# Feed-forward tiles laid as one stream over all chunks of a fused recurrent and feed-forward block

**Trace summary.** The page is one execution under the profiler, slowest core; times in us unless marked ns, Lnnn a source line. Parts: engine busy times, 40 slices in busy tenths (PEclk is TensorE's granted clock), DMA queues, the critical chain, the costliest instruction groups (busy, mean ns, idle before and its releaser), DMA issues.

```text
span 3494.0 us, 28214 instructions
## 1 busy us (share of the span) xinstructions
PE 3324.9 (95%) x8600; PEld 1633.4 (47%) x8600; DVE 3005.5 (86%) x2464; ACT 1905.0 (55%) x3668; POOL 554.8 (16%) x707
## 2 busy tenths in 40 slices
PE   8999899799899999999989999999999999997978
PEld 3334344354345545554434545554444555544436
DVE  3259999889868999888977999989898898889995
ACT  2267664556656544456746655455775644444442
POOL 0001111112111111121212111112222111112221
PEclk9999999899999999999999999999999999998989
DMA  3256676888768777887868777789788877888887
GB/s 128 84 175 171 186 180 181 209 210 200 212 155 254 191 196 201 235 205 201 210 177 225 208 189 204 205 228 220 192 193 206 238 210 188 202 235 190 204 212 203
DMA packets 257814, 691.13 MB, mean 198 GB/s; under 512 B 34432, under 2 KB 89728, under 8 KB 253568
## 3 DMA queue, kind: packets, MB, share of 16 engines
q0 software_dynamic: 86896, 278.96, 40.4%
q1 hardware_dynamic: 147152, 341.16, 29.6%
q10 hardware_dynamic: 23616, 69.22, 5.5%
HBM read 389.35 MB, written 105.12 MB: 142 GB/s over the span
## 4 chain that ended last, share of the span: by engine, by line
PE 74%; DVE 13%; issue 7%; DMA 5%; ACT 1%; SPq 0%; DVEq 0%; POOL 0%; ACTq 0%; POOLq 0%
PE pm L418 60%; PE p_out L418 9%; DVE work L853 5%; DMA work<-work 3%; DVE work L842 3%; PE p_st L478 2%; PE p_ssm L465 1%; DVE work L861 1%; DMA wts<-in_w_g 1%; DVE ut L922 1%; DVE work L898 1%; ACT decay L586 0%; DVE yin L904 0%; PE p_ssm L441 0%; PE p_st L418 0%
## 5 line engine op out<-in xcount | busy, mean ns | idle before, releaser
L418 PE MATMUL pm<-xn,wts 128*128 128x512 f32 x4096 | 1802.5, 599 | 67.8 <-DMA wts<-in_w_g 42.0
L418 PEld LDWEIGHTS pm<-xn,wts 128*128 128x128 f32 x4096 | 782.3, 192 | 1060.4 <-issue 1051.5
L853 DVE TENSOR_TENSOR_SCAN work<-decay,work 128x1028 f32<-128x1028 f32 x512 | 1162.4, 2291 | 24.7 <-ACT decay L586 15.8
L586 ACT ACTIVATE decay<-unit,aneg 128x256 f32<-128x256 f32 x2048 | 865.3, 496 | 303.7 <-DVE work L853 300.6
L418 PE MATMUL pm<-hid,wts 128*128 128x512 f32 x2048 | 900.6, 598 | 50.9 <-ACT hid L660 48.1
L418 PEld LDWEIGHTS pm<-hid,wts 128*128 128x128 f32 x2048 | 391.2, 192 | 544.8 <-issue 494.0
L861 DVE TENSOR_TENSOR work<-work,cbc 128x2048 f32<-128x2048 f32 x256 | 587.0, 2293 | 36.9 <-DMA cbc<-bc_d 10.3
L842 DVE TENSOR_TENSOR work<-bbc,dtu 128x2048 f32<-128x2048 f32 x256 | 585.8, 2288 | 5.0 <-DMA work<-work 0.6
L1020 POOL DMA_DIRECT2D work<-work x255 | 225.2, 883 | 1747.8 <-DVE carry L863 1723.6
L418 PE MATMUL p_out<-yin,wts 128*128 128x256 f32 x1824 | 410.6, 382 | 7.1 <-issue 7.1
L418 PEld LDWEIGHTS p_out<-yin,wts 128*128 128x128 f32 x1824 | 348.5, 192 | 88.8 <-issue 44.0
(11 more groups left out here) (102 smaller groups left out, 1698.6 us busy)
## 6 DMA issues: line engine op xcount, KB each, us to landing
work<-work POOLq DMA_DIRECT2D x382, 514.0 KB, 5.9
wts<-in_w SPq DMA_DIRECT2D x256, 512.0 KB, 4.7
wts<-in_w_o SPq DMA_DIRECT2D x128, 512.0 KB, 4.5
unit<-spill SPq DMA_DIRECT2D x128, 384.0 KB, 6.0
wts<-in_w_x SPq DMA_DIRECT2D x64, 512.0 KB, 4.4
wts<-in_w_g SPq DMA_DIRECT2D x64, 512.0 KB, 4.5
g_d<-stage POOLq DMA_DIRECT2D x128, 256.0 KB, 7.2
spill<-ut ACTq DMA_DIRECT2D x76, 256.0 KB, 2.6
```

The lines of the kernel that those rows point to most:

```text
L418: mm = pe.matmul(out, lhsT=wts[:, n % NW, k], rhs=rhs[:, k], start=start and k == 0, stop=stop and k == 7)
L586: ins = act.activation(decay[:, block_no % 2, n, 1:], unit[:, U % NU, 0], ACT.Exp, scale=aneg[:, a:a + 1])
L853: dve.tensor_tensor_scan(flat, decay[:, n % 2].rearrange("p n t -> p (n t)"), flat, 0.0, ALU.mult, ALU.add).then_inc(decay_free, 1)
```

**Old kernel.**

| | before |
|---|---|
| time, median of 3 | 3491.71 us (3488.3 to 3493.53) |
| profiled execution | 3496.26 us, span 3494.0 us |
| TensorE (PE) busy | 3324.9 us, 95% |
| VectorE (DVE) busy | 3005.5 us, 86% |
| ScalarE (ACT) busy | 1905.0 us, 55% |
| granted TensorE clock, mean | 0.976 |
| DMA | 691.13 MB, mean 198 GB/s |

**Reference program.**

```python
xn = layernorm(x)
# state-space block
x1, gate = split(xn @ W_in.T)                  # 2 x 2048
u = silu(causal_conv4(x1) + conv_b)
ts, Bm, Cm = rms(split(u @ W_x.T, (64, 16, 16)))
dt = softplus(ts @ W_dt.T + b_dt)
state = state * exp(dt * A) + (dt * u) * Bm    # scan over the tokens
y = (sum_n(state * Cm) + u * D) * silu(gate)
s = y @ W_out.T
# feed-forward
g = silu(gelu(xn @ inter_w + inter_b) @ output_w + output_b)
out = x + s * g
```

**Modification.** A table gives the number of feed-forward tiles of each step. The tiles of all chunks are numbered as one stream, so that a half-chunk may end a chunk's feed-forward early or late, and work of two chunks can stand in one half-chunk. The lists of tiles put the other kinds where the stream turns from the first layer to the second, and the points at which ScalarE empties the banks are chosen anew. The input chunk after next is fetched by ScalarE's queue in step 6 of the second half; the copy for the residual is fetched after the steps.

```diff
@@ -51,48 +51,67 @@
-def ffn_tiles(h):
-
-    if h // 2 == NCH - 1:
-        return [4] * NI
-    return [2] * 6 + [4] * 2 if h % 2 == 0 else [6] * 6 + [4] * 2
+
+FFN = [[3, 3, 3, 4, 3, 3, 4, 5],
+       [6, 5, 6, 5, 6, 6, 2, 3],
+       [2, 1, 2, 2, 2, 1, 4, 4],
+       [6, 6, 6, 6, 5, 6, 2, 2],
+       [2, 2, 2, 1, 2, 2, 4, 3],
+       [6, 6, 5, 6, 6, 5, 4, 4],
+       [3, 3, 3, 4, 3, 3, 5, 5],
+       [6, 5, 5, 6, 5, 5, 6, 5]]
+CHUNK_F = 2 * FT
+assert sum(map(sum, FFN)) == NCH * CHUNK_F
+
+
+def first_layer(f):
+    return f % 16 < 8
 
 
 def step_tiles(h, i):
 
     c, half = h // 2, h % 2
-    f0 = sum(ffn_tiles(h)[:i]) + half * sum(ffn_tiles(h - 1))
-    f = [("f", f0 + n) for n in range(ffn_tiles(h)[i])]
+    f0 = sum(map(sum, FFN[:h])) + sum(FFN[h][:i])
+    f = [("f", f0 + n) for n in range(FFN[h][i])]
     x, g = [("x", k) for k in range(2)], [("g", k) for k in range(2)]
     out = [("out", k) for k in range(2)] if h > 0 else []
+
+    turns = [n for n in range(1, len(f)) if f[n][1] % 16 == 8]
     if c == NCH - 1:
-        return f[:3] + g + f[3:] + out if half == 0 and i < 6 else f + out
+        n = turns[0] if turns else 3
+        if half == 0 and i < 6:
+            return f[:n] + g + f[n:] + out
+        return f[:n] + out + f[n:] if turns else f + out
     if half == 0:
         if i == 0:
             return g + x + f + out
-        return x + f[:1] + g + f[1:] + out if i < 6 else x + f + out
-    if i < 6:
-        n = {0: 4, 3: 2}.get(i, 3)
-        return f[:n] + out + f[n:]
-    return g + f + out
+        if i < 6:
+            n = turns[0] if turns else max(1, len(f) - 1)
+            return x + f[:n] + g + f[n:] + out
+        return f[:turns[0]] + x + f[turns[0]:] + out if turns else x + f + out
+    if i >= 6:
+        return g + f + out
+    return f[:turns[0]] + out + f[turns[0]:] if turns else f + out
 
 
 def evictions(h, i):
 
-    points = {1: [], 2: [], 3: [], 4: []}
-    n = 0
-    for kind, k in step_tiles(h, i):
-        if (kind, k) == ("out", 0):
-            continue
-        point = [1, 2, 2, 3, 3, 4, 4, 4][n]
-        if h // 2 < NCH - 1:
-            if h % 2 == 1 and i == 3 and n == 1:
-                point = 1
-            if h % 2 == 0 and i == 0 and n == 3:
-                point = 2
-        points[point].append((h, i, kind, k))
-        n += 1
-    return points
+    tiles = [tile for tile in step_tiles(h, i) if tile != ("out", 0)]
+    points = [[1, 2, 2, 3, 3, 4, 4, 4, 4][n] for n in range(len(tiles))]
+    for n, (kind, k) in enumerate(tiles):
+        if kind == "f" and k % 16 == 7:
+            points[n] = [1, 1, 2, 2, 3, 3, 4, 4, 4][n]
+        if kind == "g" and h % 2 == 0 and i > 0:
+            points[n] = 3
+        if kind in "gx" and h % 2 == 0 and i == 0 and h // 2 < NCH - 1:
+            points[n] = 1 if n == 0 else 2
+        if kind == "g" and h == NH - 2:
+            points[n] = 3
+        if kind == "x" or (h, i) == (NH - 1, NI - 1):
+            points[n] = min(points[n], 2 if kind == "x" else 3)
+    for n in range(len(tiles) - 1, 0, -1):
+        points[n - 1] = min(points[n - 1], points[n])
+    return {point: [(h, i, *tile) for tile, its in zip(tiles, points) if its == point] for point in (1, 2, 3, 4)}
 
 
...
-F_KEY = {(key_[0] // 2, key_[3]): key_ for key_ in M_NO if key_[2:3] == ("f",)}
+F_KEY = {key_[3]: key_ for key_ in M_NO if key_[2:3] == ("f",)}
+
+assert all(F_KEY[c_ * CHUNK_F + CHUNK_F - 9][:2] < (2 * c_ + 1, 6) for c_ in range(NCH - 2))
+assert all(F_KEY[c_ * CHUNK_F][0] >= 2 * c_ - 1 + (c_ > 1) for c_ in range(NCH))
+assert all(F_KEY[c_ * CHUNK_F + CHUNK_F - 1][0] < 2 * c_ + 3 for c_ in range(NCH - 1))
...
-                    if half == 1 and i == 5:
-
-                        sp.wait_ge(product_done, max(done((h, i, kind, k)) for kind, k in step_tiles(h, i) if kind == "f"))
-                        if c + 2 < NCH:
-                            x_chunk(c + 2)
-                        elif c == NCH - 1:
-                            sp.dma_start(resid[:, :, :], xT[:, :, toks(c)].rearrange("k p t -> p k t")).then_inc(resid_in, 16)
+            sp.wait_ge(product_done, done(F_KEY[NCH * CHUNK_F - 9]))
+            sp.dma_start(resid[:, :, :], xT[:, :, toks(NCH - 1)].rearrange("k p t -> p k t")).then_inc(resid_in, 16)
...
-                        elif kind == "f" and k % 16 < 8:
-                            bank_product(key, xn[c % 2])
+                        elif kind == "f" and first_layer(k):
+                            pe.wait_ge(xn_ready, k // CHUNK_F + 1)
+                            bank_product(key, xn[k // CHUNK_F % 2])
                         elif kind == "f":
-                            pe.wait_ge(h_full, c * 8 + k // 16 * 2 + 2)
+                            pe.wait_ge(h_full, k // 16 * 2 + 2)
...
-                        elif n == 3 and ssm_job(h, i):
-                            if half == 0:
-                                ssm_products(*ssm_job(h, i))
-                            else:
-                                ssm_square_means(c + 1)
+                        if n == 3 and half == 0 and ssm_job(h, i):
+                            ssm_products(*ssm_job(h, i))
+                        if n == 5 and half == 1 and i == 0 and more:
+                            ssm_square_means(c + 1)
...
+                    if ln_next and i == NI - 2:
+
+                        act.wait_ge(product_done, done(F_KEY[c * CHUNK_F + CHUNK_F - 9]))
+                        act.dma_start(xn[c % 2][:, :, :], xT[:, :, toks(c + 2)].rearrange("k p t -> p k t")).then_inc(x_in[c % 2], 16)
```

More of the change, by code:

```diff
@@ L134 @@
             for key_ in leaving(h_, i_, point_):
-                if (key_[2] == "f" and key_[3] % 16 >= 8) or (key_[2] == "out" and key_[0] < NH - 1):
+                if (key_[2] == "f" and not first_layer(key_[3])) or (key_[2] == "out" and key_[0] < NH - 1):
                     G_NO[key_] = len(G_NO)
@@ L383, in _ @@
                         elif kind == "f":
-                            src = (w_1 if k % 16 < 8 else w_2)[k // 16 * GRP + k % 8]
+                            src = (w_1 if first_layer(k) else w_2)[k % CHUNK_F // 16 * GRP + k % 8]
                         else:
@@ L650, in hidden_tile @@
             def hidden_tile(key):
-                n = key[3] // 16 * GRP + key[3] % 8
+                n = key[3] % CHUNK_F // 16 * GRP + key[3] % 8
                 act.wait_ge(product_done, done(key))
@@ L657, in hidden_tile @@
                     for row in range(4):
-                        other = F_KEY[key[0] // 2, key[3] - row]
+                        other = F_KEY[key[3] - row]
                         act.wait_ge(evacuated[bank(other)], turn(other) + 1)
@@ L689, in evict @@
                         out_tile(key)
-                    elif k % 16 < 8:
+                    elif first_layer(k):
                         hidden_tile(key)
@@ L1039, in store_staged @@
                         pool.wait_ge(evacuated[bank(key)], turn(key) + 1)
-                        if f < 16:
-                            pool.dma_start(g_d[f % 8, :, toks(h0 // 2)], stage[:, n % NG]).then_inc(staged_out[n % NG], 16)
+                        if f % CHUNK_F < 16:
+                            pool.dma_start(g_d[f % 8, :, toks(f // CHUNK_F)], stage[:, n % NG]).then_inc(staged_out[n % NG], 16)
                         else:
-                            pool.dma_start(g_d[f % 8, :, toks(h0 // 2)], stage[:, n % NG], accum_op=ALU.add)\
+                            pool.dma_start(g_d[f % 8, :, toks(f // CHUNK_F)], stage[:, n % NG], accum_op=ALU.add)\
                                 .then_inc(staged_out[n % NG], 16)
@@ L1111, in _ @@
             wait_staged(len(G_NO))
-            pool.wait_ge(product_done, done((NH - 1, NI - 1, "f", 63)))
+            pool.wait_ge(product_done, done(F_KEY[NCH * CHUNK_F - 1]))
             pool.dma_start(gate_last[:, :, :], g_d[:, :, toks(NCH - 1)].rearrange("m p t -> p m t")).then_inc(g_last_in, 16)
```

**Effect.** Change in run time: -3.0%.

The kernel takes 3387.24 us (median of 4 runs, 3383.31 to 3388.41) against 3492.62 us beside it: a ratio of 0.9698, 95% interval 0.9682 to 0.9715, or 105 us less. The prediction said 3378 us, between 3340 and 3425.

A forecast was written before the change was run, and what follows sets the result against it. TensorE was taken to bound the second to next-to-last half-chunks, VectorE the last until the change. Savings of 42 twice, 7 twice and 22 twice, less 26 lost, gave 116 us: 3378 us, range 3340 to 3425.

The forecast's parts named there:

- TensorE is the limit in the middle, and a tile is worth 6.87 us there until VectorE's own pace of about 47 us a step binds: Second to next-to-last half-chunk: each feed-forward tile moved out saves 6.87 us until VectorE's work, about 47 us a step, binds.
- The first half-chunk takes most of its 8 more tiles for nothing: First half-chunk, 20 to 28 tiles: most of the 8 more go into time that VectorE sets anyway.
- The last half-chunk takes 11 more tiles for 26 us: Last half-chunk, 32 to 43 tiles: 76 us of products added, a loss of 26 us, becoming bound by TensorE.
- The way to slower, denser weight loads that delay VectorE's DMA additions: DMA already 0.83 busy in the last part; denser weight loads delay VectorE's additions and the late chunk: 3515 us; slower 0.04.
- 42 us saved in the fourth half-chunk: Fourth half-chunk, 44 to 39 tiles: TensorE's products sum to 378 us against 436; a saving of 42 us was taken.
- The fetch no longer holds up the weight queue, within those savings: Input chunk on ScalarE's queue: late gate weights, costing 42.0 us, no longer held up; counted within the half-chunk savings.

**Why the prediction was right, and where its terms were off.**

**How the sum came out.** The prediction added up gains and losses by half-chunk (256 tokens each, eight in all). It came to 116 us; the span of the profiled executions fell by 108. Predicted and measured, in us: the second half-chunk 42 and 40.8 saved, the third 7 and 11.4, the fourth 42 and 26.5, the fifth 7 and 10.0, the sixth 22 and 22.7, the seventh 22 and 28.9, the last 26 and 23.0 lost. The first and what stands ahead of it had no term in the sum and lost 7.4 and 1.7. The terms were 26 us too good in some places and 18 us too bad in others, so the total is nearer than its terms, and that part is luck.

**The main cause.** The gain comes from moving feed-forward tiles out of stretches where TensorE sets the time, or has to wait beside other work, into stretches where VectorE sets it. With the tiles moved and the old fetch of the input chunk kept, the kernel took 3387.45 us against 3490.84 before, a ratio of 0.9709: all of the measured 0.9698 within the intervals. With the new code and fetches but the old count of tiles in each step it took 3464.05 us, 0.9921, 77 us more than the changed kernel. With the counts evened out inside each chunk, but no tile carried over a chunk's border, it took 3428.55 us. So 35.5 of the 77 us come from the even counts and 41 from crossing the borders. The tiles filled idle time: TensorE was idle for 22.4, 33.4 and 67.0 us in the first, second and last half-chunk before, and for 0, 7.1 and 17.4 us after.

**TensorE is the limit in the middle, and a tile is worth 6.87 us there until VectorE's own pace of about 47 us a step binds: right.** The nearest comparison is the kernel with each chunk's 64 tiles kept to itself. Against it the change does 2 tiles fewer in the sixth half-chunk and saves 13.1 us (6.5 each), and 3 fewer in the seventh and saves 18.2 (6.1 each). In the third it does 5 fewer for 18.3 us (3.7 each) and in the fifth 2 fewer for 4.5 (2.3 each): there seven of the eight steps last 46.6 us after the change, which is VectorE's pace. In the last it does 11 more and pays 20.5 (1.9 each). The difference of these prices is what carrying tiles over the borders earns. They come from one profiled execution of each kernel, whose steps also differ a little in other ways.

**The first half-chunk takes most of its 8 more tiles for nothing: nearly right.** It took 7.4 us more for 55 us of added products, since TensorE had 22.4 us of idle time there and had none after.

**The last half-chunk takes 11 more tiles for 26 us: size right, reason half right.** It took 23.0 us more for 75.6 us of added products. The prediction said that TensorE would become the limit. Of the 23.0 us, 11.0 lie before VectorE's last result, which came 363.1 us after the half-chunk's start instead of 352.1. Up to there VectorE's listed waits are for DMA transfers alone, 7.7 us before and 18.5 after, in this order:

```profile
DVE work L898 <- DMA work<-work: 5.0, 3, 3.5
DVE work L861 <- DMA cbc<-bc_d: 2.1, 1, 2.1
DVE work L842 <- DMA work<-work: 0.6, 1, 0.6
```

```profile
DVE work L920 <- DMA work<-work: 13.4, 7, 2.7
DVE work L883 <- DMA cbc<-bc_d: 5.1, 1, 5.1
```

These 10.8 us match the 11.0. The other 12 us lie behind VectorE's last result, and they are TensorE's: it worked at tiles until 3313 us and began the closing products 4 us before VectorE was done, where before it had begun them 15 us before. Its waits in the half-chunk fell from 63.8 to 14.3 us. Of TensorE in the kernel after:

```profile
3258.31 55.10 PE L436 MATMUL pm<-hid,wts 128*128 128x512 f32 x128
3313.24 7.07 PE L436 MATMUL p_out<-yin,wts 128*128 128x256 f32 x32
3324.23 6.49 PE L436 MATMUL p_ssm<-yin,wts 128*128 128x256 f32 x16 [3.92 <-DMA wts<-in_w_o]
```

**The way to slower, denser weight loads that delay VectorE's DMA additions: it came, but small.** In the last half-chunk it is the 10.8 us above, where the prediction feared a time of 3515 us; no run shows that the denser weight loads caused it. Over the kernel VectorE's waits for DMA additions before its sums went from 44.2 to 41.6 us.

**42 us saved in the fourth half-chunk: mis-sized, 26.5 measured.** The prediction pooled the half-chunk: TensorE's products sum to 378 us against 436 then, and it took 42 of these 58 us. But the last two steps have other work, the normalising of the next input chunk. Steps 6 and 7 in windows, of the kernel before and then after (length, busy us of TensorE, its weight loads, VectorE, ScalarE, GpSimd, granted clock, DMA share, GB/s):

```profile
1774.10:1916.50 142.40, 129.56 (x323) 61.06 (x321) 104.08 (x86) 79.85 (x146) 27.11 (x35) 0.95 0.78 209
```

```profile
1730.00:1846.80 116.80, 101.03 (x252) 48.10 (x250) 103.81 (x86) 72.49 (x137) 23.27 (x31) 0.94 0.82 217
```

These two steps lost 25.6 us, with eight feed-forward tiles cut to four; that is all of the half-chunk's gain but 1 us. Steps 0 to 5, with 35 tiles instead of 36, went from 306.9 to 306.1 us. After the change steps 6 and 7 take 116.8 us though TensorE's products there sum, at 6.87 us a tile, to about 87 and VectorE's work to 103.8. A part of the difference is a chain through all three engines that begins with the late input chunk. TensorE, then ScalarE, then VectorE, after:

```profile
1737.39 7.03 PE L436 MATMUL pm<-hid,wts 128*128 128x512 f32 x16
1751.05 9.76 PE L450 MATMUL p_ssm<-xn,par 128*128 128x512 f32 x16 [6.63 <-DMA xn<-in_xT]
...
1768.66 7.17 PE L436 MATMUL p_out<-yin,wts 128*128 128x256 f32 x32
```

```profile
1775.87 0.38 ACT L695 ACTIVATE stage<-p_out 128x256 f32<-128x256 f32 x1 [7.56 <-PE p_out L436]
1776.27 1.28 ACT L650 ACT_TABLE_LOAD   x1
1777.56 1.15 ACT L650 ACTIVATE ut<-ut 128x512 f32<-128x512 f32 x2
...
1782.05 1.28 ACT L727 ACT_TABLE_LOAD   x1
...
1784.65 1.28 ACT L731 ACT_TABLE_LOAD   x1
```

```profile
1786.60 0.69 DVE L955 SCALAR_TENSOR_TENSOR dtb<-dtb 128x512 f32<-128x512 f32 x1 [7.86 <-ACT dtb L731]
```

TensorE waits 6.6 us for the chunk and takes 9.8 us for the mean's products instead of 6.9; the output pair behind them ends at 1775.8; ScalarE has waited 7.6 us for it, and has three table loads and a softplus to do before VectorE may go on, which has waited 7.9. With the chunk fetched early again, on the same tiles, TensorE does not wait for it, VectorE's wait at this place is 4.7 us, and steps 6 and 7 take 111.2 us. So the late chunk cost 5.6 us of the 15.5 missed. The rest is open: taking two tiles out of the half-chunk's first five steps gave 425.0 us instead of 422.7, but that kernel had a new wait of 15.7 us.

The Trainium skill, in "ScalarE: Activation LUTs", section "What ACT_TABLE_LOAD costs", gives about 1283 ns for a load, and the trace has 1.28 us; it adds about 1380 ns of drain for each switch, and no such gap stands here: the load at 1776.27 begins 0.02 us after the copy before it ends, and the next activation 0.01 us after the load.

**The fetch no longer holds up the weight queue, within those savings: right, and worth nothing measurable on the moved tiles.** On the old tiles the new fetches alone took 3454.11 us, 37 us less: the old fetch had kept the weight queue waiting for the last product of step 5 and put 2 MB ahead of the next weights. In the second half-chunk before:

```profile
939.19 0.38 SPq L336 DMA_DIRECT2D xn<-in_xT  x1
...
941.86 1.06 SPq L323 DMA_DIRECT2D wts<-in_w_g  x2
```

```profile
954.00 9.81 PE L418 MATMUL pm<-xn,wts 128*128 128x512 f32 x16 [14.84 <-DMA wts<-in_w_g]
...
964.79 7.13 PE L418 MATMUL pm<-xn,wts 128*128 128x512 f32 x16
```

The wait was 14.8 us here and 12.8 us in the fourth half-chunk. In the sixth no chunk is fetched, yet the queue still waited for the last product of step 5 (23.6 us), and TensorE then waited 7.0 us for its gate weights. As an estimate from these three waits, about half of the long ones goes with the queue's own wait and half with the 2 MB. The new fetches took all three away. In the changed kernel they left waits of 2.8 and 6.6 us for the late chunk. The prediction had foreseen such waits and held them harmless, since VectorE has more to do there than TensorE; it has, and the second of them still cost 5.6 us.

On the moved tiles the old fetch had no measurable price: 3387.45 us, though TensorE waited 24.3 us for gate weights again. So the gains of the two parts, 37 and 103 us, do not add up to 140 but to 105. Why the waits cost nothing there is not shown.

A tile behind such a wait is slow because of the clock: it took 9.8 us instead of 6.9, and the granted clock was 0.73 from 954 to 964 us, where it was 1.00 from 1123 to 1173 us, with TensorE busy throughout. The Trainium skill, in "TensorE: Matmul & The Clock Gate", section "Part 1: The HAM clock gate (the "warmup" mystery)", says that an idle array gets 1.2 GHz and a busy one 2.4. The trace agrees: in the last half-chunk before, TensorE did nothing from 3340 to 3353 us, and the granted clock there was 0.50, which is the lower of these two levels. Over the kernel the mean rose from 0.976 to 0.991 as the waits went.

**A term that the prediction did not have.** In the first step of a second half-chunk the change also moves one small product (the square means of the projection) behind two more tiles. With this put back, the kernel took 3396.53 us, about 9 us more. In its trace the fourth and sixth half-chunks are 5.6 and 5.4 us longer, and the second, where a wait of 17.8 us had stood before the change, is not.

**What to carry to other kernels.**

Where two engines work side by side step by step, price a unit of movable work in each stretch before moving it: here a tile was worth 6 to 6.5 us where TensorE set the time, 2 to 4 us where VectorE's pace was near, and cost 2 us in the last half-chunk, and only the difference of prices is earned. Take the price where the unit stands, not over a longer stretch: over the last chunk as a whole 8 more tiles seem to cost 0.3 us each, because one half gained 18 us and the other lost 20. Look for other work in single steps before pooling a whole stage; the one half-chunk whose last two steps also normalise a chunk was missed by 15 us. When a table of counts is changed, look at what hangs on the positions too: a shift by two tiles brought an output product in front of the result that it needs, and cost a wait of 15.7 us.

**What the runs showed that was not expected.**

- Two parts of one change were worth 37 and 103 us alone and 105 together: an effect of a part measured on the old kernel said nothing of its worth in the new one.
- An input chunk of 2 MB took 13.5 and 17.0 us from issue to landing on ScalarE's queue in the busy middle, where the four chunk loads of the sync queue before had taken 8.2 to 13.3. TensorE waited 6.6 us for the later one, and VectorE's wait three engines on was 7.9 us instead of the 4.7 with an early chunk.
- In the last half-chunk the mean DMA share rose only from 0.82 to 0.84, but VectorE's waits for transfers went from 7.7 to 18.5 us.
